# A Runge-Kutta scan with a feed-forward network beside it: the drive's three matmuls behind the coupling's eight on th_hi

## The chip, the cores and the metric

One core of a Trainium2 chip. The metric is the time of one execution on the device in microseconds (us), less is better. Engines: TensorE (PE; PEld is its weight load), VectorE (DVE), ScalarE (ACT), GpSimd (POOL), SyncE (SP, which issues the DMAs).

## The reference, cut to what matters

```python
def _derivative(q, p, drive, coupling, bias):
    i_couple = jnp.tanh(q) @ coupling.T
    dq = q - q ** 3 / 3.0 - p + drive + i_couple + bias
    dp = EPSILON * (q + ALPHA - BETA * p)
    return (dq, dp)
...
# _rk4_step: four derivatives, each at a point that needs the one before
# scan over T = 128 steps; state q, p: 16 x 256; drive = x[:, t]
...
# x + FFN(q of every step): a shared gated FFN (704) and 8 experts (176 each), the top 2 of them
```

So 128 steps of four dependent stages, 512 in all, and an FFN (router, up, silu, down) on the 2048 resulting vectors that the scan doesn't wait for.

## The kernel before, in words

Features lie on partitions: q is two chunks (KC = 2) of 128 features by 16 batch elements, a tile 128x32. A block is 8 steps, 32 stages; there are 16 blocks. While the scan runs block b, the FFN of block b-1 (and the end of b-2) is worked off in pieces that tables at the head of the file (UP_AT, DOWN_AT, SPREAD_AT and others) assign to the scan's stages by hand. `units(st)` counts TensorE's FFN work of a stage: 6 for a half tile of the up projection (six fp16 matmuls), 8 for a down tile (two fp32 matmuls, four in the trace) or the router, 4 for a spread group.

One stage n, engine by engine:
- ScalarE waits for q_ready (the q of this stage), writes th_hi = tanh(q) in fp16 (L439, semaphore hi_ready), then th = tanh(q) in fp32 (L440, tanh_ready).
- VectorE computes th_lo = th - th_hi in fp16 (L820, lo_ready), and beside it the cubic part, `force` (L831) and further sums such as v (L784); at last L848, q of the next stage = coup_ps times a factor plus force, which waits for TensorE's and VectorE's `summands` and sends q_ready. Pieces of the FFN (L895) and of the preparation of weights and of x stand in between.
- TensorE (`couple`) waits for q_ready, since L848 reads coup_ps; then the drive, three bf16 matmuls with a scaled identity ident_u on xb, x_rest and x_low, which add x in three parts (L554, with start on the first, which clears the bank); then up to 3 warming matmuls (L558, table WARM, only in stages whose FFN work before them was under 11 units, and only from stage 33 on), which write to columns of the bank that nobody reads; then it waits for hi_ready and issues eight fp16 matmuls on th_hi (L565), waits for lo_ready and issues four on th_lo (L571). Then follow the FFN's pieces of this stage (L629 up, L646 down, L603 spread, L584 router), which the next stage's `couple` stands behind.

All matmuls of an engine run in program order. In the first of each 16 stages the drive also waits for x_split (L550), which VectorE sends when x_rest and x_low of the coming half block are made (L730, L734). The other places where TensorE waits twice ahead of one instruction are L514/L515 in the setup, L531/L536, L579/L582 and L639/L644. In the first block there is no FFN; weights are scaled and split there and in the second one.

Of the kernel before, what the change touches and what calls it, by code (L numbers as in the profile page):

```python
# [31 lines left out]
CB = KC * B  # L32
STEPS = 8
# [115 lines left out]
HALF = STEPS // 2  # L149
# [10 lines left out]
def program(nc, x, cond, coupling, bias, w_up, w_down, w_route, identity, spread, iota, e_base, out):  # L160
    ctx = ExitStack()
    with ctx:
        def sb(name, shape, dt=F32):
            return ctx.enter_context(nc.sbuf_tensor(name, shape, dt))

        def pb(name):
            return ctx.enter_context(nc.psum_tensor(name, [P, 512], F32))

        def sem(name):
            return ctx.enter_context(nc.semaphore(name))  # L170
# [17 lines left out]
        xb = sb("xb", [P, T, KC, B])  # L188
        x_rest = sb("x_rest", [P, T, KC, B])
        x_low = sb("x_low", [P, T, KC, B], BF16)  # L190
        ident_u = sb("ident_u", [P, P], BF16)
# [17 lines left out]
        th_hi = sb("th_hi", [P, KC, B], F16)  # L209
# [33 lines left out]
        coup_ps = pb("coup_ps")  # L243
# [20 lines left out]
        x_split = sem("x_split")  # L264
# [95 lines left out]
        def upper(x, steps):  # L360

            return x[:, steps].rearrange("p t m b -> p (t m b)").bitcast(BF16)[:, 1::2]

        def flat(x, steps):

            return x[:, steps].rearrange("p t m b -> p (t m b)")
# [137 lines left out]
        def _(pe):  # L504
# [37 lines left out]
            def couple(b, st):  # L542

                n = b * STAGES + st
                if n == 0:
                    pe.wait_ge(setup_v, 10)
                else:
                    pe.wait_ge(q_ready, n)
                if st % (4 * HALF) == 0:
                    pe.wait_ge(x_split, 4 * b + 2 + 2 * (st // (4 * HALF)))  # L550
                t = b * STEPS + st // 4
                at = slice(t, t + 1)
                for x, piece in enumerate((upper(xb, at), upper(x_rest, at), flat(x_low, at))):
                    nc.tensor.matmul(coup_ps[:, 0:CB], ident_u[:], piece, start=x == 0, stop=False,  # L554
                                     skip_group_check=True)
                if n > STAGES:
                    for _ in range(WARM[st - 1]):
                        nc.tensor.matmul(coup_ps[:, 2 * P:3 * P], c16[:, 0, 0, 0:P], c16[:, 0, 0, 0:P],  # L558
                                         start=False, stop=True, skip_group_check=True)

                pe.wait_ge(hi_ready, n + 1)
                for part in range(2):
                    for m in range(KC):
                        for k in range(KC):
                            nc.tensor.matmul(coup_ps[:, m * B:(m + 1) * B], c16[:, part, k, m * P:(m + 1) * P],  # L565
                                             th_hi[:, k, :], start=False, stop=False, skip_group_check=True)

                pe.wait_ge(lo_ready, b * STAGES + st + 1)
                for m in range(KC):
                    for k in range(KC):  # L570
                        last = nc.tensor.matmul(coup_ps[:, m * B:(m + 1) * B], c16[:, 0, k, m * P:(m + 1) * P],  # L571
                                                th_lo[:, k, :], start=False, stop=True, skip_group_check=True)
                last.then_inc(summands, 1)
# [78 lines left out]
            def one_block(b):  # L652
                for st in range(STAGES):
                    couple(b, st)
                    prepare(b * STAGES + st)
                    if b == 1 and st == 0:
                        pe.wait_ge(in_wd, 2 * 16)
                        pe.wait_ge(in_const, 4 * 16)
                    for f, at in ffn_stages(b, st)[::-1]:
                        ffn(f, at)  # L660
                    if b == 0 and STAGES // 2 <= st < min(REST_AT):

                        for _ in range(8):
                            nc.tensor.matmul(up_ps[0][:, 0:P], c16[:, 0, 0, 0:P], c16[:, 0, 0, 0:P], start=True,
                                             stop=True)
# [358 lines left out]
```

## Time and profile before

| | |
|---|---|
| time, three runs | 655.67, 658.51, 655.66 us (median 655.67) |
| the profiled execution's own time | 658.68 us, of which the span is 656.9 |
| granted TensorE clock, mean | 0.992 |
| busy | TensorE 97%, its weight load 93%, VectorE 93%, ScalarE 56%, GpSimd 30% |
| matmuls | 12839, of them L554 3 x 512, L565 8 x 512, L571 4 x 512 |
| chain that ended last | TensorE 90%, VectorE 8% |

A matmul's row lasts from its start until its result is out, so rows of one engine overlap: eight matmuls of 0.17 us each can start 0.025 us apart. How far apart the starts of two instructions are tells what the engine could do; the sum of the rows does not. An x8 in a row of the timeline merges eight instructions, and its time reaches from the start of the first to the end of the last. Times are us from the start of the span; the second column is the duration.

### The profile page before, as it was taken

To read this page: it belongs to the slowest core of one execution; us is meant where nothing else is said; L and a number is where in the kernel's file an instruction comes from. 1 tells how busy PE (TensorE), PEld (TensorE's weight loads), DVE (VectorE), ACT (ScalarE), POOL (GpSimd) and SP (SyncE) were. 2 spreads that over 40 slices of the span, in tenths; PEclk is the share of its full clock that TensorE was granted. 3 is DMA by queue.
4 is the path that set the end of the run, shared out by engine and by line. 5 is a ranking of instruction groups with operands and counts; after the bars stand their busy time and mean duration, and the time that the engine had idled before them with its cause. 6 is when DMAs were issued, how large, how long until landed. Compare 5 with 4: busy or idle time off the path is not lost.

```text
span 656.9 us, 33948 instructions
## 1 busy us (share of the span) xinstructions
PE 637.9 (97%) x12839; PEld 610.6 (93%) x12839; DVE 614.0 (93%) x4540; ACT 365.4 (56%) x1880; POOL 194.0 (30%) x436
## 2 busy tenths in 40 slices
PE   3899999999999999999999999999999999999998
PEld 2689899999999999999999999999999999999997
DVE  6998999999999999999999999999999999999951
ACT  4776655555555555556555555555556555554643
POOL 0002133242323334232333423233342323323244
PEclk9997999999999999999999999999999999999999
DMA  7800000000000000000000000000000000000000
GB/s 297 279 2 2 4 2 4 11 3 11 4 11 3 3 12 2 12 2 12 3 4 10 4 12 3 11 4 2 12 4 11 3 12 2 4 12 3 11 3 17
DMA packets 9059, 13.65 MB, mean 21 GB/s; under 512 B 1568, under 2 KB 8032, under 8 KB 8256
## 3 DMA queue, kind: packets, MB, share of 16 engines
q1 hardware_dynamic: 8896, 11.50, 5.2%
q8 instruction: 100, 1.64, 1.0%
q14 instruction: 63, 0.52, 0.3%
HBM read 9.40 MB, written 2.10 MB: 17 GB/s over the span
## 4 chain that ended last, share of the span: by engine, by line
PE 90%; DVE 8%; DMA 0%; issue 0%; ACT 0%; POOL 0%; DVEq 0%; SPq 0%
PE up_ps L629 28%; PE down_ps L646 21%; PE coup_ps L565 15%; PE coup_ps L571 13%; PE coup_ps L554 5%; PE coup_ps L558 3%; PE route_ps L603 2%; DVE q L848 1%; PE route_ps L584 1%; DVE w L772 1%; DVE force L831 1%; DVE th_lo L820 1%; DVE square_ps L817 1%; DVE square_ps L813 1%; DVE p_sum L784 1%; DVE y L784 0%
## 5 line engine op out<-in xcount | busy, mean ns | idle before, releaser
L629 PE MATMUL up_ps<-q_hi,w 128*128 128x128 f16 x2176 | 236.4, 219 | 0.2 <-POOL q_lo L926 0.2
L963 POOL TENSOR_TENSOR hidden<-hidden,comb_s 128x128 f32<-128x128 f32 x272 | 123.3, 456 | 297.7 <-ACT th_hi L439 290.2
L439 ACT ACTIVATE th_hi<-q 128x32 f16<-128x32 f32 x384 | 88.1, 229 | 213.6 <-DVE q L848 211.9
L629 PE MATMUL up_ps<-q_lo,w 128*128 128x128 f16 x1088 | 199.7, 220 | 0.0
L565 PE MATMUL coup_ps<-th_hi,c 128*128 128x16 f16 x4096 | 180.7, 171 | 0.2
L646 PE MATMUL down_ps<-hidden,wd 128*128 128x128 f32 x1088 | 180.8, 290 | 0.0
L629 PEld LDWEIGHTS up_ps<-q_hi,w 128*128 128x128 f16 x2176 | 176.2, 98 | 0.7 <-POOL q_lo L926 0.4
L565 PEld LDWEIGHTS coup_ps<-th_hi,c 128*128 128x128 f16 x4096 | 138.8, 96 | 4.6
L646 PEld LDWEIGHTS down_ps<-hidden,wd 128*128 128x128 f32 x1088 | 141.9, 191 | 0.0
L571 PE MATMUL coup_ps<-th_lo,c 128*128 128x16 f16 x2048 | 131.4, 173 | 0.4 <-DVE th_lo L820 0.3
L480 ACT ACTIVATE act_s<-up_ps,unscale 128x128 f32<-128x128 f32 x272 | 98.9, 364 | 13.8 <-PE up_ps L629 10.1
L629 PEld LDWEIGHTS up_ps<-q_lo,w 128*128 128x128 f16 x1088 | 105.9, 97 | 0.1
L554 PE MATMUL coup_ps<-xb,ident_u 128*128 128x32 bf16 x512 | 92.9, 181 | 10.1 <-DVE q L848 4.4
L571 PEld LDWEIGHTS coup_ps<-th_lo,c 128*128 128x128 f16 x2048 | 85.7, 97 | 16.2 <-DVE th_lo L820 0.7
L848 DVE SCALAR_TENSOR_TENSOR q<-coup_ps,c_un,force 128x32 f32<-128x32 f32 x384 | 96.3, 251 | 4.6 <-PE coup_ps L571 2.5
L820 DVE TENSOR_TENSOR th_lo<-th_ps,th_hi 128x32 f16<-128x32 f32 x512 | 97.8, 191 | 1.0 <-ACT th_ps L440 1.0
L554 PE MATMUL coup_ps<-x_rest,ident_u 128*128 128x32 bf16 x512 | 90.9, 178 | 0.0
L554 PE MATMUL coup_ps<-x_low,ident_u 128*128 128x32 bf16 x512 | 90.6, 177 | 0.0
L895 DVE TENSOR_TENSOR hidden<-act_s,up_ps 128x128 f32<-128x128 f32 x272 | 76.3, 281 | 13.2 <-ACT act_s L480 13.2
L813 DVE SCALAR_TENSOR_TENSOR square_ps<-q 128x32 f32<-128x32 f32 x384 | 76.6, 199 | 0.0
L817 DVE SCALAR_TENSOR_TENSOR square_ps<-square_ps,q 128x32 f32<-128x32 f32 x384 | 76.5, 199 | 0.0
L784 DVE SCALAR_TENSOR_TENSOR p_sum<-q,p_sum 128x32 f32<-128x32 f32 x384 | 71.0, 185 | 0.0
(107 smaller groups left out, 1098.8 us busy)
## 6 DMA issues: line engine op xcount, KB each, us to landing
wf<-in_w_up SPq DMA_DIRECT2D x4, 1056.0 KB, 8.3
wd<-in_w_down SPq DMA_DIRECT2D x1, 2048.0 KB, 21.0
out<-out_s SPq DMA_DIRECT2D x16, 128.0 KB, 2.2
xs<-in_x SPq DMA_DIRECT2D x1, 1920.0 KB, 17.3
sel<-in_spread SPq DMA_DIRECT2D x1, 408.0 KB, 17.1
cf<-in_coupling SPq DMA_DIRECT2D x1, 256.0 KB, 2.6
xs<-in_x SPq DMA_DIRECT2D x1, 128.0 KB, 2.4
ident<-in_identity SPq DMA_DIRECT2D x1, 64.0 KB, 2.5
```

Source lines behind the costliest of these rows:

```text
L439: nc.scalar.activation(th_hi[:], q[:], ACT.Tanh).then_inc(hi_ready, 1)
L480: nc.scalar.activation(act_s[:, j % 4, :], up_ps[(f * TILES + j) % UPS][:, 0:TOK], ACT.Silu, scale=unscale[:, 1:2]).then_inc(silu_ready, 1)
L554: nc.tensor.matmul(coup_ps[:, 0:CB], ident_u[:], piece, start=x == 0, stop=False, skip_group_check=True)
L565: nc.tensor.matmul(coup_ps[:, m * B:(m + 1) * B], c16[:, part, k, m * P:(m + 1) * P], th_hi[:, k, :], start=False, stop=False, skip_group_ ...
L571: last = nc.tensor.matmul(coup_ps[:, m * B:(m + 1) * B], c16[:, 0, k, m * P:(m + 1) * P], th_lo[:, k, :], start=False, stop=True, skip_gro ...
L629: last = nc.tensor.matmul(up_ps[(f * TILES + j) % UPS][:, h * TOK:(h + 1) * TOK], w16[:, part, k, h, j * P:(j + 1) * P], q[:, k, :], start ...
L646: last = nc.tensor.matmul(down_ps[:, m * TOK:(m + 1) * TOK], wd[:, j, m * P:(m + 1) * P], hidden[:, j, :], start=j == m == 0, stop=j == TI ...
L813: nc.vector.scalar_tensor_tensor(square, q, THIRD[k], q, ALU.mult, ALU.mult).then_inc(squared, 1)
L817: nc.vector.scalar_tensor_tensor(cubic, square, LINEAR[k], q, ALU.subtract, ALU.mult).then_inc(cubed, 1)
L820: nc.vector.tensor_tensor(th_lo[:], th, th_hi[:], ALU.subtract).then_inc(lo_ready, 1)
L848: nc.vector.scalar_tensor_tensor(q_raw[:] if k == 3 else q_in[k + 1][:], coup_ps[:, 0:CB].rearrange("p (m b) -> p m b", m=KC), c_un[:, (0, ...
L963: nc.gpsimd.tensor_tensor(hidden[:, j, :], hidden[:, j, :], comb_s[:, j, :], ALU.mult).then_inc(weighed, 1)
```

## The change

The three drive matmuls of a stage are issued behind the eight on th_hi, ahead of the wait for lo_ready. The start flag, which clears the bank, goes from the first drive matmul to the first coupling matmul. The wait on x_split moves with the drive; the wait on q_ready stays where it was. In stages with L558 that matmul now stands right behind q_ready; in the others the wait on hi_ready follows it at once.

```diff
                 else:
                     pe.wait_ge(q_ready, n)
-                if st % (4 * HALF) == 0:
-                    pe.wait_ge(x_split, 4 * b + 2 + 2 * (st // (4 * HALF)))
-                t = b * STEPS + st // 4
-                at = slice(t, t + 1)
-                for x, piece in enumerate((upper(xb, at), upper(x_rest, at), flat(x_low, at))):
-                    nc.tensor.matmul(coup_ps[:, 0:CB], ident_u[:], piece, start=x == 0, stop=False,
-                                     skip_group_check=True)
                 if n > STAGES:
                     for _ in range(WARM[st - 1]):
                         nc.tensor.matmul(coup_ps[:, 2 * P:3 * P], c16[:, 0, 0, 0:P], c16[:, 0, 0, 0:P],
...
                             nc.tensor.matmul(coup_ps[:, m * B:(m + 1) * B], c16[:, part, k, m * P:(m + 1) * P],
-                                             th_hi[:, k, :], start=False, stop=False, skip_group_check=True)
+                                             th_hi[:, k, :], start=part == m == k == 0, stop=False,
+                                             skip_group_check=True)
+                if st % (4 * HALF) == 0:
+                    pe.wait_ge(x_split, 4 * b + 2 + 2 * (st // (4 * HALF)))
+                t = b * STEPS + st // 4
+                at = slice(t, t + 1)
+                for piece in (upper(xb, at), upper(x_rest, at), flat(x_low, at)):
+                    nc.tensor.matmul(coup_ps[:, 0:CB], ident_u[:], piece, start=False, stop=False,
+                                     skip_group_check=True)
```

## Rows read from the trace of the kernel before

**Rows 1.** The page's first part: busy time, share of the span, instructions.
```profile
PE 637.9 (97%) x12839; PEld 610.6 (93%) x12839; DVE 614.0 (93%) x4540; ACT 365.4 (56%) x1880; POOL 194.0 (30%) x436
```
**Rows 2.** Timeline of VectorE, 290.6 to 302.8: start, duration, engine, line, operation.
```profile
290.71 0.25 DVE L848 SCALAR_TENSOR_TENSOR q<-coup_ps,c_un,force 128x32 f32<-128x32 f32 x1
291.89 0.25 DVE L848 SCALAR_TENSOR_TENSOR q<-coup_ps,c_un,force 128x32 f32<-128x32 f32 x1
...
296.64 0.25 DVE L848 SCALAR_TENSOR_TENSOR q<-coup_ps,c_un,force 128x32 f32<-128x32 f32 x1
297.86 0.25 DVE L848 SCALAR_TENSOR_TENSOR q<-coup_ps,c_un,force 128x32 f32<-128x32 f32 x1
299.07 0.25 DVE L848 SCALAR_TENSOR_TENSOR q_raw<-coup_ps,c_un,force 128x32 f32<-128x32 f32 x1
300.28 0.25 DVE L848 SCALAR_TENSOR_TENSOR q<-coup_ps,c_un,force 128x32 f32<-128x32 f32 x1
```
**Rows 3.** Timeline of the stage that starts at 290.71.
```profile
291.00 0.23 ACT L439 ACTIVATE th_hi<-q 128x32 f16<-128x32 f32 x1 [0.44 <-DVE q L848]
...
291.27 0.27 PEld L565 LDWEIGHTS coup_ps<-th_hi,c 128*128 128x128 f16 x8
...
291.35 0.19 DVE L820 TENSOR_TENSOR th_lo<-th_ps,th_hi 128x32 f16<-128x32 f32 x1
...
291.59 0.17 PEld L571 LDWEIGHTS coup_ps<-th_lo,c 128*128 128x128 f16 x4
```
**Rows 4.** Timeline of the stage that starts at 296.64.
```profile
297.29 0.18 PE L554 MATMUL coup_ps<-xb,ident_u 128*128 128x32 bf16 x1
297.30 0.10 PEld L554 LDWEIGHTS coup_ps<-x_rest,ident_u 128*128 128x128 bf16 x1
...
297.35 0.27 PEld L565 LDWEIGHTS coup_ps<-th_hi,c 128*128 128x128 f16 x8
...
297.55 0.17 PEld L571 LDWEIGHTS coup_ps<-th_lo,c 128*128 128x128 f16 x4
```
**Rows 5.** Timeline of the stage that starts at 299.07.
```profile
299.96 0.26 PE L571 MATMUL coup_ps<-th_lo,c 128*128 128x16 f16 x4
...
300.16 0.18 DVE L784 SCALAR_TENSOR_TENSOR v<-p_now,q_trace 128x32 f32<-128x32 f32 x1
```
**Rows 6.** Timeline of the scan's first stage, 9.0 to 12.
```profile
9.65 0.29 DVE L734 SCALAR_TENSOR_TENSOR x_low<-x_rest 128x128 bf16<-128x128 f32 x1
...
9.96 0.18 DVE L820 TENSOR_TENSOR th_lo<-th_ps,th_hi 128x32 f16<-128x32 f32 x1
10.05 0.10 PEld L554 LDWEIGHTS coup_ps<-xb,ident_u 128*128 128x128 bf16 x1 [4.03 <-DVE p_now L721]
...
10.39 0.18 DVE L784 SCALAR_TENSOR_TENSOR v<-p_now,q_trace 128x32 f32<-128x32 f32 x1
10.67 0.25 DVE L848 SCALAR_TENSOR_TENSOR q<-coup_ps,c_un,force 128x32 f32<-128x32 f32 x1
```
**Rows 7.** Lines L550, L515: instructions, ns (min/median/max), first and last start.
```profile
L550 PEldq EVENT_SEMAPHORE  x32: 51/51/51, 10.0 to 609.4; - x32
...
L515 PEldq EVENT_SEMAPHORE  x1: 51/51/51, 4.4 to 4.4; - x1
```
**Rows 8.** Timeline of the setup, 4.3 to 4.8.
```profile
3.67 0.69 DVE L690 TENSOR_REDUCE most<-cf 128x1 f32<-128x512 f32 x1 [1.93 <-DMA ident<-in_identity]
...
4.47 0.11 PEld L507 LDWEIGHTS route_ps<-ident,most 128*1 128x1 f32 x2 [4.47 <-DMA ident<-in_identity]
```
**Rows 9.** Timeline of a stage of the first block, from 15.57.
```profile
16.13 0.29 PEld L565 LDWEIGHTS coup_ps<-th_hi,c 128*128 128x128 f16 x8
...
16.45 0.18 PEld L571 LDWEIGHTS coup_ps<-th_lo,c 128*128 128x128 f16 x4
```
**Rows 10.** Windows: stretch, length, busy (x) of PE, PEld, DVE, ACT, POOL, granted clock, DMA, GB/s.
```profile
50.00:57.80 7.80, 7.80 (x121) 7.65 (x119) 5.37 (x41) 3.90 (x17) 2.52 (x3) 0.50 0.01 3
...
59.00:657.00 598.00, 593.81 (x12119) 572.11 (x12118) 564.60 (x4190) 326.76 (x1738) 191.28 (x429) 1.00 0.03 7
```

## The prediction, made before the changed kernel was run

> **What bounds the kernel now.** I read the page's first part, then the starts of the VectorE operation that ends a stage, then the timeline of single stages. TensorE is busy 97% of the span [rows 1], which suggests that it is the bound, but most of that is overlapping matmuls. The stage lengths say more. The scan has 512 stages, and each ends in L848. Its starts are 1.18 us apart in some stages, 1.21 to 1.22 in others [rows 2], with a pattern that repeats in every block of 32, so three different things close a stage.
>
> A common stage, the one that starts at 290.71 [rows 2, 3]: th_hi is ready at 291.00 + 0.23 = 291.23, and the first weight load of L565 starts at 291.27, 0.05 later (the usual delay from a producer's end). The eight L565 loads take 0.20 (0.27 less one load's 0.10, plus one step of 0.025), so TensorE could start on L571 at 291.47. It starts at 291.59, which is th_lo's end (291.35 + 0.19 = 291.54) plus the same 0.05. So the stage is closed by ScalarE's two tanh, then VectorE's th_lo, then L571, then L848 (0.30 after L571's first load). TensorE has 0.12 us free there, and the drive's matmuls lie ahead of L565, before th_hi comes, in time in which TensorE would wait anyway.
>
> A stage behind heavy FFN work, the one that starts at 296.64 [rows 2, 4]: the first drive matmul starts only at 297.29, because fp32 matmuls of the FFN end there. L565 follows at once and L571's load stands exactly 0.20 behind L565's. TensorE closes this stage: 1.22 us.
>
> A first stage of a step (n a multiple of 4), the one that starts at 299.07 [rows 2, 5]: L571's matmuls end at 299.96 + 0.26 = 300.22, L848 would follow 0.04 later, and it starts at 300.28 since VectorE began the v operation (L784) only at 300.16. VectorE closes it, with 0.02 to 0.03 of slack for TensorE.
>
> From the code (`units`): the heaviest FFN work, 14 units, stands ahead of stages 10, 11, 19, 24, 25, 28 and 29 of a block: seven TensorE-bound stages. Of the other 25, six are multiples of 4 (0, 4, 8, 12, 16, 20) and 19 are of the common kind. Eight stages (0, 1, 2, 6, 8, 18, 20, 30) have L558's warming matmuls, from the second block's second stage on.
>
> **The change, part by part.**
>
> Order alone. The three drive matmuls cost three steps of 0.025, some 0.08 us (two of them are 0.05, [rows 4]). In the TensorE-bound stages the sum of the fifteen matmuls is the same in either order: 0. In a common stage L565 can start at 291.27 in either order. Behind it 0.12 is free, and the three steps fill 0.08 of it, so L571 still starts at 291.59 with 0.04 to spare. What covers the 0.08 is the wait for th_lo; without that cover it would be 0.08 in each such stage. So the order alone costs nothing in the steady part. The wait on x_split goes with the drive. It is long met there (x_split is made a block ahead), and nothing queues behind it. No DMA and no work of SP, POOL, ScalarE or VectorE is moved.
>
> At the start of the scan the order gains. Today the drive's first load waits for x_low (9.65 + 0.29 = 9.94) until 10.05, and the eight L565 stand behind it although th_hi has long been there [rows 6]. In the new order they run earlier, and L571 starts with th_lo: 9.96 + 0.18 + 0.05 = 10.19, L848 at 10.49 by the 0.30 above, or 10.51 by the v operation (10.39 plus the 0.12 of [rows 5]), instead of 10.67. Gain: 0.16 us, once.
>
> The waits. This is the term that decides. Today the wait on q_ready sits on the drive's first load (with nothing else but x_split, twice a block) and the wait on hi_ready alone on L565's. In the new order, wherever no L558 matmul lies between them, the two waits fall on one instruction: the first L565. The trace shows what becomes of a second wait: a sequencer instruction EVENT_SEMAPHORE of 51 ns, named by the line of the second wait_ge. L550 (x_split behind q_ready) has it 32 times, exactly in the 32 stages in which L550 is reached, and L515 once [rows 7]. The first wait stays on the instruction; so hi_ready, the late one, would be on the added instruction. Two of those 33 were the last thing to come: at L550 in the first stage, from 9.94 to the load at 10.05 [rows 6], and at L515, from 3.67 + 0.69 = 4.36 to the load at 4.47 [rows 8]. Both are 0.11, against 0.05 for a wait on the load itself [rows 3]. The price of a late second wait is thus 0.06 us. The bounds, since no row shows it in the steady stage: below, 0.05, the instruction's own duration; above, 0.08, that plus the step to the next load. The two late cases lie between and I take 0.06.
>
> The Trainium skill ("Perfetto Trace Analysis", Identifying Dependency Chains) says that an instruction that waits on several engines may get EventSemaphore instructions ahead of it. By that rule the moved L565, which waits for VectorE and ScalarE, gets one, and the total is the one below; without it the order alone remains, 655.5. This trace agrees at L550 and L515.
>
> What that does, kind by kind, in stages without L558 (24 of 32):
> - Common kind, fourteen a block (3, 5, 7, 9, 13, 14, 15, 17, 21, 22, 23, 26, 27, 31): L565's first load at 291.27 + 0.06 = 291.33 to 291.34, eight steps 0.20, three steps 0.08, so L571's at 291.62 instead of 291.59 [rows 3]. The 0.04 to spare takes part of the 0.06, and 0.02 to 0.03 is left; I take 0.028, near the upper end, since the absolute times give 0.03. Behind the late L565 stand the drive, L571 and the FFN's pieces; L848 waits for L571, and all the rest shifts with it. Fourteen full blocks: 196 x 0.028 = 5.5 us.
> - TensorE-bound kind, seven a block: the load at 296.64 + 0.63 = 297.27, some 0.02 ahead of the matmul, against a matmul at 297.29 today [rows 4]. 0 to 0.01; I take 0.003. 98 x 0.003 = 0.3 us.
> - Multiples of 4 (4, 12, 16): VectorE's slack of 0.02 to 0.03 covers it [rows 5]. 0; if v were earlier, 42 x 0.03 = 1.3 us. VectorE would be late next.
> - First block, stages 1 to 16: no FFN, steps of 0.027, no spare beyond 0.02. L565 at 16.13 + 0.06, eight steps 0.22, three 0.08: 16.49 instead of 16.45 [rows 9]. 16 x 0.04 = 0.6 us.
> - The rest of the first two blocks is mostly bound by the preparation of the weights on VectorE and ScalarE; some seven stages are of the common kind: 7 x 0.03 = 0.2 us.
> - The eight stages with L558: the wait on q_ready sits on L558 and hi_ready alone on L565. 0.
>
> Sum: 5.5 + 0.3 + 0.6 + 0.2 - 0.16 = 6.4 us. Against the profiled execution's own 658.68 that is 665.1. That execution is at the level of the highest of the three runs (658.51), 3.0 above the median 655.67; against the median the same sum gives 662.1, and that is the forecast.
>
> **The rivals.**
>
> A. No price for the second wait (it is merged, or its delay lies in time that is free). It decides as soon as the delay is under 0.04. Then the order alone counts: -0.16, 655.5, no change. For it: only two late cases were seen, both in setup. Against: both are 0.11. Chance 0.12.
>
> B. Faster: the drive fills the wait for th_lo and so shortens the TensorE-bound stages from 1.21 to 1.18. Seven in each of fifteen blocks by 0.03 is 3.2 us, with the 0.16 of the start 3.3: 652.3. It needs a gap between L565 and L571 in those stages. The stage of [rows 4] shows none (0.20 for eight steps). Chance 0.03.
>
> C. The clock. From 50 to 57.8 us TensorE was granted 0.50 (1.2 GHz) and did 121 matmuls in 7.8 us, 64 ns each, against 49 ns each at 1.00 [rows 10]. Should the longer wait ahead of L565 bring such stretches back in the steady part, each 10 us of it costs some 2.4 us, and three of them 7 us more: 669. The Trainium skill ("TensorE: Matmul & The Clock Gate", What's actually happening) says that recent busyness decides the clock. Against it: 1.00 was held over 598 us with a wait of 0.12 in each common stage. Chance 0.02.
>
> **How the numbers follow.** My forecast has 0.83. Its own ends: with 0.05 for the second wait the common stage loses 0.015, 2.9 us, with the small terms 3.5; with 0.08 it loses 0.045, 8.8 us, with the small terms and 0.7 of the multiples of 4, 10.4. That is 659.2 to 666.1. I give 658.9 to 666.1, which leaves out A, B and C. What a measurement can tell here is about 0.5%, 3.3 us. Slower: the forecast's 0.83 less 0.01 for its lowest end, plus 0.02 for C, 0.84. Same: A and that end, 0.13. Faster: B, 0.03.
>
> **What would show it.** In the changed kernel: EVENT_SEMAPHORE at the hi_ready wait some 390 times; L565's first load 0.11 behind th_hi's end, not 0.05, in common stages, and 0.05 where L558 runs; L571's load right behind the drive's third, with L848 1.21 apart where it was 1.18; TensorE-bound stages and multiples of 4 unchanged; the first L848 at 10.51. No such instructions and stages of 1.18 would prove A; L565 late but L571 still at th_lo plus 0.05 would show that I mis-sized the spare; granted clock under 1.00 behind 59 us would be C.

## The result, and the profile after

| | before | after |
|---|---|---|
| time, five executions each | 655.66 to 658.53, median 656.88 us | 667.05 to 667.33, median 667.24 us |
| ratio | | 1.0141, 95% interval 1.0122 to 1.0160 |
| the profiled execution's own time, span | 658.68, 656.9 | 667.23, 665.4 |
| granted TensorE clock, mean | 0.992 | 0.992 |

The change makes the kernel slower by 1.4%. Between the two profiled executions, which have the same mean granted clock, it is 8.55 us (1.3%). The forecast had the direction and the mechanism, 662.1 us and a range up to 666.1; the time lies above it.

In the changed kernel the drive is L566, the coupling on th_hi L558, the coupling on th_lo L572, th_lo L821, force L832, the operation that ends a stage L849, the warming matmuls L551. First, one line's instructions over the whole run, and the group of L558's weight loads (busy, mean ns, idle time ahead and what ended it):

```profile
L554 PEldq EVENT_SEMAPHORE  x393: 51/51/51, 7.1 to 636.7; - x197
```
```profile
L558 PEld LDWEIGHTS coup_ps<-th_hi,c 128*128 128x128 f16 x4096 | 142.5, 96 | 69.2 <-issue 32.9 <-DVE q L849 10.8 <-DVE q_raw L849 5.2
```

There are 393 added sequencer instructions at the line of the wait on hi_ready, one for every stage without warming matmuls (33 up to stage 32, then 24 in each of 15 blocks). And TensorE's weight loads on th_hi now have 69.2 us of idle time ahead of them. Most of that isn't the loss: these loads are now the first ones behind the wait, in the drive's place. The run with swapped waits below, which loses nothing, has 52.6 us ahead of the same loads:

```profile
L562 PEld LDWEIGHTS coup_ps<-th_hi,c 128*128 128x128 f16 x4096 | 144.5, 97 | 52.6 <-ACT th_hi L439 19.8
```

What differs is 16.6 us more, and the name: 32.9 us are put down to "issue", idle time for which the profile sees no other engine at fault, where the swapped run has th_hi.

The timeline of a common stage, number 5 of its block, the counterpart of [rows 3]:

```profile
294.47 0.25 DVE L849 SCALAR_TENSOR_TENSOR q<-coup_ps,c_un,force 128x32 f32<-128x32 f32 x1
294.75 0.23 ACT L439 ACTIVATE th_hi<-q 128x32 f16<-128x32 f32 x1 [0.45 <-DVE q L849]
...
295.09 0.28 PEld L558 LDWEIGHTS coup_ps<-th_hi,c 128*128 128x128 f16 x8 [0.15 <-issue]
295.10 0.19 DVE L821 TENSOR_TENSOR th_lo<-th_ps,th_hi 128x32 f16<-128x32 f32 x1
295.12 0.34 PE L558 MATMUL coup_ps<-th_hi,c 128*128 128x16 f16 x8
...
295.30 0.10 PEld L566 LDWEIGHTS coup_ps<-xb,ident_u 128*128 128x128 bf16 x1
...
295.38 0.17 PEld L572 LDWEIGHTS coup_ps<-th_lo,c 128*128 128x128 f16 x4
...
295.68 0.25 DVE L849 SCALAR_TENSOR_TENSOR q<-coup_ps,c_un,force 128x32 f32<-128x32 f32 x1
```

th_hi ends at 294.98, and the first load of L558 starts at 295.09: 0.11 later, where [rows 3] had 0.05. From there TensorE has no pause: loads at 295.09, 295.30, 295.38. th_lo is there at 295.29 (295.10 + 0.19) and would have allowed L572 at 295.34; it starts at 295.38, 0.03 to 0.04 late. The stage lasts 1.21 to 1.22 where it was 1.18.

The starts of L849 from a stage behind 14 units on, the counterpart of [rows 2]:

```profile
300.51 0.25 DVE L849 SCALAR_TENSOR_TENSOR q<-coup_ps,c_un,force 128x32 f32<-128x32 f32 x1
301.73 0.25 DVE L849 SCALAR_TENSOR_TENSOR q<-coup_ps,c_un,force 128x32 f32<-128x32 f32 x1
302.94 0.25 DVE L849 SCALAR_TENSOR_TENSOR q_raw<-coup_ps,c_un,force 128x32 f32<-128x32 f32 x1
304.16 0.25 DVE L849 SCALAR_TENSOR_TENSOR q<-coup_ps,c_un,force 128x32 f32<-128x32 f32 x1
305.38 0.25 DVE L849 SCALAR_TENSOR_TENSOR q<-coup_ps,c_un,force 128x32 f32<-128x32 f32 x1
```

What was a pattern of 1.18, 1.21 and 1.22 is now one step of 1.21 to 1.22 for TensorE-bound, first and common stages alike, as far as they have no warming matmuls: one chain (late load, eight, three, four matmuls, L849) closes them. The stages with warming matmuls last what they lasted, to 0.002.

The scan's first stage, the counterpart of [rows 6]:

```profile
9.56 0.29 DVE L735 SCALAR_TENSOR_TENSOR x_low<-x_rest 128x128 bf16<-128x128 f32 x1
...
9.90 0.10 PEld L566 LDWEIGHTS coup_ps<-xb,ident_u 128*128 128x128 bf16 x1 [0.89 <-DVE x_low L735]
...
10.19 0.19 DVE L832 SCALAR_TENSOR_TENSOR force<-p_now,square_ps 128x32 f32<-128x32 f32 x1
10.42 0.25 DVE L849 SCALAR_TENSOR_TENSOR q<-coup_ps,c_un,force 128x32 f32<-128x32 f32 x1
```

L849 starts at 10.42, not 10.67. VectorE was 0.09 ahead here already (x_low at 9.56, not 9.65), so 0.16 is the reordering. From x_low's end to L849 it is 0.73 in every trace here with the drive ahead, and 0.57 to 0.58 in every one with it behind. The drive's load now carries its late wait alone and starts 0.05 behind x_low's end; in [rows 6] the same wait, as second one, took 0.11.

### The profile page after: what moved, and what is told of

It reads as the page before. It is cut to its first block, busy times and chain, and to the rows that moved or that the text cites. A ratio compares the mean times of both kernels' runs of the same rounds, so it can differ in the third digit from the quotient of the medians.

```text
span 665.4 us, 34309 instructions
## 1 busy us (share of the span) xinstructions
PE 635.3 (95%) x12839; PEld 584.3 (88%) x12839; DVE 619.6 (93%) x4540; ACT 365.8 (55%) x1880; POOL 195.3 (29%) x436
## 4 chain that ended last, share of the span: by engine, by line
PE 88%; DVE 9%; issue 1%; ACT 1%; DMA 0%; POOL 0%; DVEq 0%; SPq 0%
PE up_ps L630 27%; PE down_ps L647 20%; PE coup_ps L558 20%; PE coup_ps L572 7%; PE coup_ps L566 6%; PE coup_ps L551 3%; PE route_ps L604 2%; DVE q L849 1%; DVE w L773 1%; PE route_ps L585 1%; DVE force L832 1%; DVE th_lo L821 1%; DVE square_ps L818 1%; DVE square_ps L814 1%; DVE p_sum L785 1%
## 5 line engine op out<-in xcount | busy, mean ns | idle before, releaser
L558 PEld LDWEIGHTS coup_ps<-th_hi,c 128*128 128x128 f16 x4096 | 142.5, 96 | 69.2 <-issue 32.9
L558 PE MATMUL coup_ps<-th_hi,c 128*128 128x16 f16 x4096 | 178.8, 170 | 21.1 <-ACT th_hi L439 13.4
L572 PE MATMUL coup_ps<-th_lo,c 128*128 128x16 f16 x2048 | 126.9, 170 | 0.0
L849 DVE SCALAR_TENSOR_TENSOR q<-coup_ps,c_un,force 128x32 f32<-128x32 f32 x384 | 96.1, 250 | 5.2 <-PE coup_ps L572 2.5
L821 DVE TENSOR_TENSOR th_lo<-th_ps,th_hi 128x32 f16<-128x32 f32 x512 | 97.7, 191 | 1.0 <-ACT th_ps L440 1.0
L566 PE MATMUL coup_ps<-xb,ident_u 128*128 128x32 bf16 x512 | 90.7, 177 | 0.8 <-DVE x_low L735 0.8
L566 PE MATMUL coup_ps<-x_rest,ident_u 128*128 128x32 bf16 x512 | 90.6, 177 | 0.0
L566 PE MATMUL coup_ps<-x_low,ident_u 128*128 128x32 bf16 x512 | 90.5, 177 | 0.0
L572 PEld LDWEIGHTS coup_ps<-th_lo,c 128*128 128x128 f16 x2048 | 87.1, 96 | 0.2
```

What stands on the lines that cost most here:

```text
L821: nc.vector.tensor_tensor(th_lo[:], th, th_hi[:], ALU.subtract).then_inc(lo_ready, 1)
L849: nc.vector.scalar_tensor_tensor(q_raw[:] if k == 3 else q_in[k + 1][:], coup_ps[:, 0:CB].rearrange("p (m b) -> p m b", m=KC), c_un[:, (0, ...
```

## The experiments

Ratios are against the kernel before, run on the same chip in the same job. Between jobs the time of the kernel before moved by up to 2.5 us, so absolute times are compared only within one.

**Which of the two waits is on the added instruction.** Changed kernel, the waits ahead of the first coupling matmul in the other order:

```diff
+                warm = WARM[st - 1] if n > STAGES else 0
+                if not warm:
+                    pe.wait_ge(hi_ready, n + 1)
                 if n == 0:
                     pe.wait_ge(setup_v, 10)
                 else:
                     pe.wait_ge(q_ready, n)
...
-                pe.wait_ge(hi_ready, n + 1)
+                if warm:
+                    pe.wait_ge(hi_ready, n + 1)
                 for part in range(2):
```

> The changed kernel with the two waits ahead of the first coupling matmul in the other order (hi_ready first, q_ready second) wherever no warming matmul stands between them. Theory (the late wait lands on the added EVENT_SEMAPHORE, and the order of the matmuls costs nothing): the added instruction now waits for q_ready, which is long met; L558's equivalent first load is 0.05 us behind th_hi's end in every stage, common stages are back at 1.18, stages with 14 units of FFN at 1.21 to 1.22; total some 10 us under the changed kernel's 667.2, that is 655.5 to 658.5, within 0.3% of the kernel before. Rival (the order of the matmuls itself costs, the drive is too long for the wait on th_lo): no faster than 665. Rival 2 (any second wait costs, early or late): 665 or more.

Measured: ratio 0.9993, interval 0.9978 to 1.0007 (median 658.96 against 659.34). The whole loss is gone, with the matmuls in the changed order. Timeline of stage 5 of the same block:

```profile
290.47 0.23 ACT L439 ACTIVATE th_hi<-q 128x32 f16<-128x32 f32 x1 [0.44 <-DVE q L853]
...
290.75 0.27 PEld L562 LDWEIGHTS coup_ps<-th_hi,c 128*128 128x128 f16 x8
...
290.94 0.10 PEld L570 LDWEIGHTS coup_ps<-xb,ident_u 128*128 128x128 bf16 x1
...
291.06 0.16 PEld L576 LDWEIGHTS coup_ps<-th_lo,c 128*128 128x128 f16 x4
```

The load follows th_hi's end (290.70) by 0.05 again. And the added instructions are still there, 392 of them at the line of the second wait, now q_ready (the very first stage waits for the setup in its place and has the 393rd at that line):

```profile
L551 PEldq EVENT_SEMAPHORE  x392: 51/51/51, 10.8 to 627.4; - x196
```

So it isn't the instruction that costs. It costs when its semaphore is the one that comes last. The rivals (the order itself costs; any second wait costs) fall.

**Without the added instruction.** Changed kernel, no wait on q_ready where hi_ready covers it:

```diff
                 if n == 0:
                     pe.wait_ge(setup_v, 10)
-                else:
+                elif n > STAGES and WARM[st - 1]:
                     pe.wait_ge(q_ready, n)
```

> The changed kernel without the wait on q_ready where no warming matmul stands behind it (hi_ready, which ScalarE sends only after it has seen q_ready, covers it). Theory: as the run with swapped waits, within 0.3 us of it, since an early EVENT_SEMAPHORE costs nothing; no EVENT_SEMAPHORE at the hi_ready wait. If the early one costs something too, this run is faster than the one with swapped waits by that.

Measured: 0.9994, 0.9979 to 1.0009 (median 658.85). The medians of this run and the one before it are 0.1 us apart, with intervals of about 1 us to either side, and its trace has one EVENT_SEMAPHORE at these waits instead of 393: the early ones cost nothing that can be measured.

**The price, with nothing moved.** Kernel before, with a wait that is long met written ahead of the one on lo_ready, which so becomes the second:

```diff
+                pe.wait_ge(hi_ready, n + 1)
                 pe.wait_ge(lo_ready, b * STAGES + st + 1)
```

> The kernel before (drive ahead, nothing moved) with a redundant wait on hi_ready written ahead of the wait on lo_ready, so that lo_ready becomes the second wait of L571's first matmul, in all 512 stages. Theory (a late second wait costs 0.062 us until the load and some 0.01 more in the following steps, wherever nothing else covers it): common stages 1.18 to 1.25, first stages of a step 1.21 to 1.255, stages behind 14 units of FFN 1.21 to about 1.255; 19 x 0.07 + 6 x 0.045 + 7 x 0.045 = 1.9 us a block, with 16 blocks some 30 us: 684 to 690. Rival (the loss of the changed kernel comes from the moved drive and not from the wait): within 2 us of the kernel before.

Measured: 1.0528, 1.0510 to 1.0546 (median 693.38 against 659.34). One redundant line costs 5%, a little over what was expected. Timeline of stage 5:

```profile
305.09 0.19 DVE L821 TENSOR_TENSOR th_lo<-th_ps,th_hi 128x32 f16<-128x32 f32 x1
305.40 0.18 PEld L572 LDWEIGHTS coup_ps<-th_lo,c 128*128 128x128 f16 x4
305.43 0.24 PE L572 MATMUL coup_ps<-th_lo,c 128*128 128x16 f16 x4
305.71 0.25 DVE L849 SCALAR_TENSOR_TENSOR q<-coup_ps,c_un,force 128x32 f32<-128x32 f32 x1
```

From th_lo's end (305.28) to the load 0.12 instead of 0.05, and from the load to the first matmul 0.03 instead of nearly nothing. Common stages take 1.256 (median over 14 blocks), 0.075 more. So a late second wait costs 0.061 until the load and 0.014 behind it, 0.075 in all, on a path without any cover. Stages behind 14 units take 0.042 to 0.048 more, near the expected 0.045 (stage 11 only 0.035), except stage 10 of each block, which lasts 1.48: there one VectorE operation (y) lasts some 0.3 longer. The extra matmul run below has the same in the same stage, the changed kernel has not. Why was not found; it makes 3.7 us of the 34.

**What the three levels of the kernel before are.** The kernel before, run again, unchanged.

> The kernel before, unchanged, to see what its three levels (655.7, 656.9, 658.5) are. Theory: they go with where TensorE's stretch of granted clock 0.5 (47.6 to 57.9 us in the profiled execution at 658.7) falls or how long it is; the executions at 655.7 then show another mean granted clock than those at 658.5. Rival: same clock at all levels, so the difference lies elsewhere. The changed kernel's five executions all lay within 0.3 us, at the side of the highest level.

Measured: 0.9998, 0.9986 to 1.0011, twelve executions from 657.04 to 660.13. Those at a mean granted clock of 0.997 took 657.0 and 657.4, the six at 0.992 took 659.0 to 659.7, the two at 0.991 took 659.4 and 659.8, and the two at 0.990 took 660.0 and 660.1. In this run the time goes by and large with the mean clock, as the theory has it. The two traces of this kernel differ in the stretch at half clock around the start of the second block: 47.6 to 57.9 us in the first, 45.2 to 58.9 here. Stretch 32 to 65 us of both (the last three numbers are granted clock, DMA share, GB/s):

```profile
32.00:65.00 33.00, 32.06 (x555) 30.34 (x554) 30.19 (x223) 23.37 (x86) 4.04 (x8) 0.84 0.01 2
```
```profile
32.00:65.00 33.00, 32.24 (x534) 30.49 (x532) 29.37 (x215) 22.50 (x82) 3.33 (x5) 0.79 0.01 2
```

At 0.84 TensorE got 555 matmuls done in these 33 us, at 0.79 it was 534. From the scan's first L848 to the last of the second block it takes 1.0 us more, of the 1.4 by which the spans differ.

But the mean clock isn't all of it. Other executions of the unchanged kernel took 661.7 and 661.8 at 0.992 and 658.7 at 0.997, and beside the three runs with more matmuls below, two at 0.997 took 658.4 where four of the six at 0.992 took 658.5 to 658.8. A part is in the traces: weight loads of one kind between 34 and 39 us, in the kernel before and in the run with swapped waits (ns: min/median/max).

```profile
L539 PEld LDWEIGHTS up_ps<-wf,ident_w x17: 187/190/263, 33.8 to 38.9; 128*128 128x128 f32 x17
```
```profile
L539 PEld LDWEIGHTS up_ps<-wf,ident_w x13: 192/333/337, 33.7 to 39.0; 128*128 128x128 f32 x13
```

Both views print a granted clock of 1.00 for this stretch. Yet 333 ns is what such loads take in the stretch granted 0.50 (334 in the trace of before, 52 to 53 us). So TensorE ran at half clock at the start of the scan too, about 5 us longer in the swapped run than in the kernel before, and the mean of 0.997 counts only the 3.4 us that followed at 52.6. The swapped waits' span of 656.4 thus isn't a gain over the 656.9 of before; stage by stage, its last 14 blocks take what they took before.

The five executions of before scatter over 2.9 us while those of after (all at 0.992) lie within 0.3. The same levels may be the reason, but the clocks of the former are not on record, so this isn't shown.

**How much room is behind the eight matmuls.** The kernel with swapped waits, with k more 128x32 matmuls behind the drive into columns that nobody reads (k = 1, then 3), and the changed kernel with k = 1:

```diff
                 for piece in (upper(xb, at), upper(x_rest, at), flat(x_low, at)):
                     nc.tensor.matmul(coup_ps[:, 0:CB], ident_u[:], piece, start=False, stop=False,
                                      skip_group_check=True)
+                for _ in range(k):
+                    nc.tensor.matmul(coup_ps[:, 2 * P:2 * P + CB], ident_u[:], flat(x_low, at), start=False,
+                                     stop=False, skip_group_check=True)
```

> The kernel with swapped waits, plus one more 128x32 matmul behind the drive in every stage, into columns that nobody reads. Theory (0.04 us to spare ahead of L571 in common stages, none in the TensorE-bound ones): common stages stay at 1.18, the seven TensorE-bound ones of a block go up by 0.025; 7 x 15 x 0.025 = 2.6 us plus some 0.3 in the first block: 0.3% to 0.6% over the kernel before. Rival (the spare is nil already, the drive behind L565 fills the wait on th_lo to the end): 0.025 in all stages but the first of a step, some 11 us, 1.6%.

Measured: 1.0023, 0.9997 to 1.0049, less in the middle than expected but not apart from it. The stages are clear, though: common ones unchanged to 0.001, the seven TensorE-bound ones 0.024 longer (means over 14 blocks).

> The same with three more such matmuls, 0.077 us a stage. Theory: common stages (19 a block) lose 0.077 less the spare of 0.04, and a few ns more because L571's four steps then follow without a pause, 0.035 to 0.045: 1.18 to some 1.22; the TensorE-bound seven lose 0.077: 1.21 to 1.29; the other first stages of a step lose 0.01 behind VectorE. 19 x 0.04 + 7 x 0.077 + 6 x 0.01 = 1.36 a block, 20 us, and 1 us in the first block: 678 to 682, 3.0% to 3.4% over the kernel before. Rival (no spare): 19 x 0.077 in place of 19 x 0.04: 31 us, 4.7%.

Measured: 1.0249, 1.0232 to 1.0266, under the expected 3.0% to 3.4%. The common stages lose 0.036, the TensorE-bound ones 0.073, the first stages 4, 12 and 16 0.006, all close; what was expected too high is the total. By the stages it is 1.23 us a block where 1.36 was expected. The rest may be the start and the second block: the four executions had mean clocks of 0.997 and 1.0, most of those of before 0.992. Timeline of stage 5:

```profile
297.25 0.27 PEld L562 LDWEIGHTS coup_ps<-th_hi,c 128*128 128x128 f16 x8
...
297.45 0.10 PEld L570 LDWEIGHTS coup_ps<-xb,ident_u 128*128 128x128 bf16 x1
...
297.52 0.14 PEld L573 LDWEIGHTS coup_ps<-x_low,ident_u 128*128 128x128 bf16 x3
297.60 0.17 PEld L579 LDWEIGHTS coup_ps<-th_lo,c 128*128 128x128 f16 x4
```

These three cost 0.075 in TensorE's steps and 0.036 in the stage. The changed kernel's common stage loses the same 0.036 with no matmul more. Both delay what stands behind the eight matmuls by 0.075, one by work, one by the late second wait. The room is 0.045 (th_lo's load would come 0.12 behind the eight, less the drive's 0.075), so the first load on th_lo comes 0.03 later, and its four steps, now without a pause ahead of them, end another 0.006 later.

> The changed kernel (late second wait on L558's equivalent) with one more 128x32 matmul behind the drive. Theory: the late wait has used up the spare, so that in the 24 stages of a block without warming matmuls TensorE runs from the first coupling matmul to the last without a pause, and each additional matmul costs its full 0.025: 24 x 15 x 0.025 = 9 us plus 0.5 in the first block, over the changed kernel; stages with warming matmuls unchanged at 1.18. That is 2.7% to 2.9% over the kernel before. Rival (the late wait is a delay of its own with room behind it): under 3 us over the changed kernel.

Measured: 1.0293, 1.0276 to 1.0310. Common stages 0.061 over before, that is 0.025 over the changed kernel; stages with warming matmuls unchanged. The late wait has used the room up, and every further matmul counts in full.

**What closes the first stages of a step.** The prediction had named the v operation. Here v is issued behind the operation that ends the stage, in the kernel before, in the one with swapped waits, and in the changed one:

```diff
-                if k == 0:
-                    add(v1[:], p_now[:], P_IN_V1, q)
-                elif k == 1:
+                if k == 1:
...
                 ).then_inc(q_ready, 1)
+                if k == 0:
+                    add(v1[:], p_now[:], P_IN_V1, q)
```

> The kernel before with the v operation (L784 of the first stage of each step) issued behind L848 and not ahead of it. Theory (VectorE closes the first stages of a step, with 0.03 us of slack for TensorE): those without 14 units of FFN (0, 4, 8, 12, 16, 20) go from 1.21 to 1.18, 24 and 28 stay at 1.21; 6 x 15 x 0.03 = 2.7 us and 0.1 to 0.2 in the first block: 0.4% faster. Rival (something else closes them, or v is then late for the next stage): no change.

> The same edit on the kernel with swapped waits. Theory: the same 2.7 us, since the matmuls' order costs nothing: 0.3% to 0.5% under the kernel before, equal to the run with v moved alone, and the fastest candidate so far with it. Rival (the drive behind L565 has no room once VectorE closes nothing): less than 1 us.

> The same edit on the changed kernel. Theory: there TensorE closes the first stages 4, 12, 16, 24, 28 (1.217), so v's place does nothing to them; only 0, 8 and 20, which have warming matmuls, go from 1.21 to 1.18: 3 x 15 x 0.03 = 1.3 us, 0.2%, for 1.012 to 1.015 over the kernel before. Rival (VectorE closes them in the changed kernel too): 2.7 us or more.

Measured: 1.0093 (1.0075 to 1.0112), 1.0094 (1.0080 to 1.0109) and 1.0160 (1.0137 to 1.0183). The first two are slower where a gain was expected. The third lies by its interval at the expected 1.012 to 1.015, but no stage got shorter in it, so that expectation was wrong in its mechanism too. Timeline of VectorE in a first stage of the first of them:

```profile
304.42 0.19 DVE L831 SCALAR_TENSOR_TENSOR force<-p_now,square_ps 128x32 f32<-128x32 f32 x1
304.64 0.25 DVE L846 SCALAR_TENSOR_TENSOR q<-coup_ps,c_un,force 128x32 f32<-128x32 f32 x1
304.81 0.18 DVE L784 SCALAR_TENSOR_TENSOR v<-p_now,q_trace 128x32 f32<-128x32 f32 x1
304.90 0.18 DVE L784 SCALAR_TENSOR_TENSOR y<-p_now,q_trace 128x32 f32<-128x32 f32 x1
```

With nothing between force and the last operation, that still starts only at force's end (304.61) plus 0.03, and the first stage lasts 1.21 as ever. So it is force's result that closes these stages; v ran in the shadow of it and cost nothing. Behind the last operation it stands ahead of the next stage's chain, th_lo comes 0.058 later there, and the second stage of each step goes from 1.18 to 1.24. In the changed kernel those 0.058 and the late wait's 0.036 run side by side, and the stage takes 1.24 too, not 1.27; so there the edit costs less: by the stages 0.23 us a block, where it costs 0.42 in the kernel before.

No version here beats the kernel before by what can be measured; the two without the late second wait equal it.

## Why the prediction was right or wrong, point by point

- What bounds the stages. Three kinds, and their membership, as read; but in the first stages of a step force's end and not v is what L848 waits for. The row that I had not looked at, from the stage of [rows 5]:

```profile
300.06 0.19 DVE L831 SCALAR_TENSOR_TENSOR force<-p_now,square_ps 128x32 f32<-128x32 f32 x1
```

  The slack of 0.02 to 0.03 that I took from v is the same from force (300.06 + 0.19 + 0.03), so this did no harm to the sum; that was luck. It did harm to three experiments.
- The order alone costs nothing in the steady part: shown by the run with swapped waits. The room of 0.04: 0.045.
- The gain at the start: 0.16, as forecast. The forecast took it from v; with v issued behind, it is the same (0.58 and 0.57 from x_low's end to the last operation), so v didn't set it there either.
- The second wait goes on an added EVENT_SEMAPHORE named by its line, some 390 times, and hi_ready is the one on it: shown, 393, and by the swap. The Trainium skill ("Perfetto Trace Analysis", Identifying Dependency Chains) names such instructions ahead of one that waits on several engines; the trace agrees, with 393 of them, ahead of loads that wait for VectorE and ScalarE. The agreement that the prediction saw at L550 is of a looser kind: both waits there are for VectorE, so two waits were enough for an added instruction.
- **The step that failed is the base**: "against the median the same sum gives 662.1, and that is the forecast". The rows of the sum come from the execution at 658.68, and on it the sum gives 665.1, 0.3% under the measured 667.2. I carried it over to the median of three executions, 655.67, 3.0 us lower. The measured 8.55 us lies inside what the range allowed for the change (up to 10.4): from 658.68 the range would have reached 669.1, from 655.67 it ended at 666.1. In the later runs the unchanged kernel took 656.3 to 661.8, mostly 658.4 to 660, so 655.67 was no level to count on. The length of the stretches at half clock accounts for part of such differences, as the run of before again shows; why two of the three executions were that fast stays open, since their clocks are not on record.
- **A term was mis-sized as well**: "The price of a late second wait is thus 0.06 us". Read to the load's start that is right (0.061). But the steps behind the load take another 0.014, as the run with nothing moved shows, so it is 0.075 in all. Against the room of 0.045, and with the 0.006 that the steps on th_lo take more without a pause, the common stage loses 0.036 in place of 0.028. With the means of the trace, 196 x 0.035 = 6.9 us instead of 5.5.
- The TensorE-bound stages lose 0.005 (0.47 us, forecast 0.3). The first stages 4, 12 and 16, put at 0, lose 0.006 (0.25 us), since 0.036 is more than VectorE's slack. Stages 1 to 16: 0.66 us (forecast 0.6). The rest of the first two blocks: 0.56 us (forecast 0.2). The start: -0.25 in this pair, of which -0.16 forecast. Together 8.55 against 6.4, with the eight warmed stages at 0.
- The range's low end. With the small terms as listed (0.9), 2.9 us for the common stages gives 3.9 and not 3.5; nothing here hangs on it.
- Rival A, no price: the run with swapped waits shows what it would have looked like. Rival B, faster: in the last 14 blocks no stage got shorter by more than 0.002. Rival C, more half clock: no; behind 65 us the granted clock is 1.00 in both.

## What to carry to other kernels

Where two waits stand ahead of one instruction, write the one that comes last first, or drop the one that the other implies: here the order of two lines is worth 1.4%, and one redundant line 5%. When moving work, list for each wait which instruction carried it before and which will carry it afterwards; a reordering that is free in matmuls can put two waits together. And take the base of a sum from the execution whose rows were used, not from a median that other executions set.

## What the runs showed that I had not expected

- An EVENT_SEMAPHORE whose semaphore comes last delays TensorE by 0.061 us until its next load and by 0.075 in all. One whose semaphore is long there costs nothing that can be measured (392 of them: medians 0.1 us apart, intervals of about 1 us).
- Its cost does not stand in its own row, which reads 51 ns whether it was late or not. It is in the idle time of the next weight load, and that is not reliably named: of 69.2 us in the changed kernel 32.9 are "<-issue", but of the 42.9 us in the run with 512 late second waits only 0.9 are.
- The mean granted clock of an execution can leave out half clock at the start. The run with swapped waits reads 0.997 against 0.992 for the kernel before, and its span is only 0.5 us shorter, since its weight loads were slow until about 39 us and not 34.
